# Memory gate and weight products run as threads at the head of the second layer, with features and weights fetched in another order

### Which function is being tuned?

```python
def exterior(p1, p2):                 # 4-vectors -> 6 coordinates, normalised
    parts = [p1[..., i] * p2[..., j] - p1[..., j] * p2[..., i] for i, j in _PAIRS4]
    L = jnp.stack(parts, axis=-1)
    n = jnp.maximum(jnp.linalg.norm(L, axis=-1, keepdims=True), 1e-12)
    return L / n
outer = Jw[..., :, None] * Jw[..., None, :]          # symmetric, 6 x 6
M_all = (shifted cumsum of outer * decay_inv) * decay_fwd
rd_M = einsum('bhti,bhtij->bhtj', rd, M_all)
score_M, score_M2 = sum(rd_M * rd, -1), sum(rd_M * rd_M, -1)
mem_score = (1 - alpha) * score_M + alpha * score_M2
gated = mean over heads of sigmoid(mem_score * mem_scale) * gate
attn_out = (seq_out + gated * mem_val) @ out_w.T + out_b
```

### What was edited?

The block between the layers goes away. Its memory gate and its weight products become threads (`memory`, `fold`) that are braided with `start` of batch 0 in the first chain of the second layer's block. Six of the eight feature transfers are issued inside the first layer, the other two and the gate's at the head of the second layer; the weights come in three pieces that ScalarE issues, and each consumer waits for the piece it needs. In the gate, only the upper half of the symmetric 6 x 6 matrix is scanned (21 scans, not 36); the rest of each row is taken from it by a second product (`ROW_B`), with one row buffer in place of two; the squares go to ScalarE and the sums of squares to TensorE. The names fV0/fV1 and fW0/fW1 change places in the products and their consumers. The two LayerNorms of the second layer are each cut in two slots, so that `JOIN` and `END` grow from 4 to 5 and from 3 to 4.

```diff
+            if i == FEATURES_EARLY:
+                sp.wait_ge(S("zn_ready"), 2 * B)
+                sp.wait_ge(S("feat_out"), 80 * FEATURES_EARLY)
+                for k in range(FEATURES_EARLY):
+                    features(sp, k, S("feat_early"))
...
+        FEATURES_EARLY = 6
+
+        def features(sp, i, loaded):
+
+            sp.dma_start(big[i * H:(i + 1) * H, 0:4096].rearrange("h (m n) -> h m n", m=4),
+                         feat[i + 1].rearrange("m (h c) t -> h m (c t)", h=H)).then_inc(loaded, 16)
...
+            with nc.Block() as block:
+                @block.sync
+                def _(sp):
+                    for i in range(FEATURES_EARLY):
+                        features(sp, i, S("feat_early"))
+                    sp.wait_ge(S("feat_early"), 16 * FEATURES_EARLY)
+            clear_block()
         close_stage()
-        SMs = [SM[0], SM[1], SC]
-        with nc.Block() as block:
-            @block.sync
-            def _(sp):
-                for i in range(B):
-                    sp.dma_start(big[i * H:(i + 1) * H, 0:4096].rearrange("h (m n) -> h m n", m=4),
-                                 feat[i + 1].rearrange("m (h c) t -> h m (c t)", h=H)).then_inc(S("feat_in"), 16)
-                sp.dma_start(Z[:, 0, :], gate_d[1:B + 1].rearrange("b h t -> (b h) t")).then_inc(S("feat_in"), 16)
-                sp.wait_ge(S("feat_in"), 16 * (B + 1))
-                sp.dma_start(arena[:, 0:LAY1_N], lay1).then_inc(S("lay1_in"), 16)
-                sp.wait_ge(S("lay1_in"), 16)
...
-                for s in range(2):
-                    st.post(dve.tensor_tensor(sqs[s], L[s], L[s], ALU.mult))
-                st.settle()
-                for s in range(2):
-                    st.post(dve.tensor_reduce(PR[0][:, s, :], sqs[s].rearrange("p c t -> p t c"), AX.X, ALU.add), S("n2_ready"))
-                dve.wait_ge(S("root_ready"), 1)
...
-                for i in range(6):
-
-                    st.post(dve.tensor_tensor(n2, L[0][:, i, :], wt, ALU.mult))
-                    st.settle()
-                    st.post(dve.tensor_tensor(outer, L[0], bc(n2, 6), ALU.mult))
-                    st.settle()
-                    for j in range(6):
-                        st.post(dve.tensor_tensor_scan(MM[:, j, 1:T + 1], dt_, outer[:, j, :], 0.0, ALU.mult, ALU.add))
-                    st.settle()
-                    if i >= 2:
-                        dve.wait_ge(S("row_summed"), i - 1)
-                    st.post(dve.tensor_tensor(rows_[i % 2], MM[:, :, 0:T], bc(rdp[:, i, :], 6), ALU.mult), S("row_ready"))
...
-                for i in range(6):
-                    fold_pe(pe, 0 if i == 0 else 16 + 3 * (i - 1), 16 + 3 * i)
-                    pe.wait_ge(S("row_ready"), i + 1)
-                    for g in range(3):
-                        ins = pe.matmul(SMs[g][:], ident, rows_[i % 2][:, 2 * g:2 * g + 2, :].rearrange("p c t -> p (c t)"),
-                                        start=i == 0, stop=i == 5)
-                    ins.then_inc(S("row_summed"), 1)
...
-        clear_block()
...
+        folds = [
+            (0, turn_square("memv")), (1, product_square("memv", wide("outw"), square("memv"))), (0, turn_biases()), (3, product_memory_bias()),
+            (0, turn_square("finv")), (0, turn_square("fQ")), (0, turn_square("fK")),
+            (5, product_half("finv", wide("fV1"), T1, 0)), (5, product_half("finv", wide("fV1"), T1, 1)),
+            (5, product_half("finv", wide("fW1"), T2, 0)), (5, product_half("finv", wide("fW1"), T2, 1)),
+            (5, product_square("finv", wide("r1"), T1r[:])),
+            (6, product_half("fQ", wide("fV0"), wide("fV1"), 0)), (6, product_half("fQ", wide("fV0"), wide("fV1"), 1)),
+            (9, product_half("fQ", T1, wide("fV0"), 0)), (9, product_half("fQ", T1, wide("fV0"), 1)),
+            (7, product_half("fK", wide("fW0"), wide("fW1"), 0)), (7, product_half("fK", wide("fW0"), wide("fW1"), 1)),
+            (11, product_half("fK", T2, wide("fW0"), 0)), (11, product_half("fK", T2, wide("fW0"), 1)),
+            (6, product_square("fQ", wide("r1"), square("r1"))),
+            (12, product_square("fQ", [T1r[:, k, :] for k in range(2)], square("fQ"))),
+            (0, turn_back(0, 0)), (0, turn_back(0, 1)), (0, turn_back(1, 0)), (0, turn_back(1, 1)),
+            (24, product_back(0, 0)), (24, product_back(0, 1)), (26, product_back(1, 0)), (26, product_back(1, 1)), (3, product_biases())]
+        FOLDS_FIRST, FOLDS = 4, len(folds)
+
+        def fold_pe(pe, pair):
+
+            for u, (needs, (pe_part, _)) in enumerate(folds):
+                if u == 0:
+                    pe.wait_ge(S("lay1_a"), 16)
+                    pe.wait_ge(S("lay1_b"), 16)
+                if u == FOLDS_FIRST:
+                    pe.wait_ge(S("lay1_c"), 16)
+                for n in range(max(needs - 2, 0), needs):
+                    pe.wait_ge(pair[n % 2].free["act"], n // 2 + 1)
+                bank_of = pair[u % 2]
+                bank_of.fill(pe_part(pe, bank_of.claim(pe)), "act")
+                yield
+
+        def fold_act(act, sa, pair):
+
+            for u, (_, (_, act_part)) in enumerate(folds):
+                bank = pair[u % 2].take(act, "act")
+                pair[u % 2].release(sa, act_part(act, bank), "act")
+                sa.settle()
+                yield
+
+        def bc(ap, n):
+            return ap.unsqueeze(1).broadcast_to([P, n, T])
+
+        MEMORY_LOOP = [[(0, 6, (0, 3)), (0, 6, (3, 6)), "rows"], [(1, 5, (1, 3)), (1, 5, (3, 6)), "rows"], [(2, 4, (2, 6)), "rows"],
+                       [(3, 3, (3, 6)), "rows"], [(4, 2, (4, 6)), "rows"], [(5, 1, (5, 6)), "rows"]]
+        MEMORY = 8 + sum(len(part) for part in MEMORY_LOOP) + 6
+
+        def memory_dve(dve, st):
+
+            sg = small[:, 0:8]
+            tmp = ROW_A[:, 0:3, :]
+
+            def exterior(s, parts):
+                p1, p2 = pl[:, 2 * s], pl[:, 2 * s + 1]
+                for lo, n, at in parts:
+                    dst = LINES[s][:, at:at + n, :]
+                    st.post(dve.tensor_tensor(dst, bc(p1[:, lo, :], n), p2[:, lo + 1:lo + 1 + n, :], ALU.mult))
+                    st.post(dve.tensor_tensor(tmp[:, 0:n, :], p1[:, lo + 1:lo + 1 + n, :], bc(p2[:, lo, :], n), ALU.mult))
+                    st.settle()
+                    st.post(dve.tensor_tensor(dst, dst, tmp[:, 0:n, :], ALU.subtract), S("line_ready"))
+                    st.settle()
+
+            dve.wait_ge(S("feat_in"), 16 * (B + 1 - FEATURES_EARLY))
+            for s in range(2):
...
+            dve.wait_ge(S("root_ready"), 1)
+            st.post(dve.memset(MM[:, :, 0:1], 0.0))
+            st.post(dve.tensor_scalar(roots[1], roots[1], 1e-12, None, ALU.max))
+            st.settle()
+            st.post(dve.reciprocal(roots[1], roots[1]))
+            st.settle()
+            yield
+            st.post(dve.tensor_tensor(LINES[0], LINES[0], bc(roots[1][:, 0, :], 6), ALU.mult))
+            for i in range(6):
+                st.post(dve.scalar_tensor_tensor(RDP[:, 5 - i, :], LINES[1][:, i, :], -1.0 if i in (1, 4) else 1.0, roots[1][:, 1, :],
+                                                 ALU.mult, ALU.mult))
+            st.settle()
+            yield
+            factor = roots[0][:, 0, :]
+            for i, parts in enumerate(MEMORY_LOOP):
+                for part in parts:
+                    if part == "rows":
+                        if i:
+                            dve.wait_ge(S("row_summed"), i)
+                        st.post(dve.tensor_tensor(ROW_A[:, i:6, :], MM[:, i:6, 0:T], bc(RDP[:, i, :], 6 - i), ALU.mult), S("row_ready"))
+                        if i < 5:
+                            st.post(dve.tensor_tensor(ROW_B[:, i:5, :], MM[:, i + 1:6, 0:T], RDP[:, i + 1:6, :], ALU.mult), S("row_ready"))
+                        st.settle()
+                    else:
+                        first, n, (lo, hi) = part
+                        if lo == first:
+                            st.post(dve.tensor_tensor(factor, LINES[0][:, i, :], weights_t, ALU.mult))
+                            st.settle()
+                            st.post(dve.tensor_tensor(OUTER[:, i:6, :], LINES[0][:, i:6, :], bc(factor, n), ALU.mult))
+                            st.settle()
+                        for j in range(lo, hi):
+                            st.post(dve.tensor_tensor_scan(MM[:, j, 1:T + 1], decays, OUTER[:, j, :], 0.0, ALU.mult, ALU.add))
+                        st.settle()
+                    yield
...
+        def memory_act(act):
...
+            for s in range(2):
+                act.wait_ge(S("line_ready"), 3 * (s + 1))
+                act.activation(SQ[1 - s], LINES[s], ACT.Square).then_inc(S("squared"), 1)
+                yield
+                yield
+            act.wait_ge(S("norms_ready"), 1)
+            act.activation(roots[1], two(NORMS), ACT.Sqrt).then_inc(S("root_ready"), 1)
+            yield
...
+        def memory_pe(pe):
+
+            def sums(i):
```

(219 more changed lines are left out.)

327 lines of the change are left out of this document (85 added, 242 removed).

### Where does the old version spend its time?

How to read it: one execution, slowest core, us unless ns; L and a number is a source line. 1 busy time by engine, 2 the same in 40 slices (tenths; PEclk the granted TensorE clock), 3 DMA queues, 4 the chain that set the end, 5 groups by cost and what they waited for, 6 DMA issues and landing times. The chain is left out here.

```text
span 2513.8 us, 38953 instructions
## 1 busy us (share of the span) xinstructions
PE 2165.9 (86%) x13569; PEld 1524.8 (61%) x13637; DVE 1337.5 (53%) x3927; ACT 996.7 (40%) x3145; POOL 365.7 (15%) x639
## 2 busy tenths in 40 slices
PE   8688998998999888978255989999999999999886
PEld 4366666666777656767133555666666666666654
DVE  7246567666444554311195666655665565657332
ACT  3133655654454444523021344544434444434221
POOL 2054244253233240000000000000000000000000
PEclk9668999998999898989577899999999999999888
DMA  8000000002322103447330000000000000000000
GB/s 312 5 9 1 5 10 10 10 10 94 116 87 83 32 29 127 168 175 242 74 128 14 2 10 10 1 10 6 9 6 9 6 5 5 6 5 5 5 1 9
DMA packets 50763, 116.27 MB, mean 46 GB/s; under 512 B 8192, under 2 KB 30464, under 8 KB 46976
## 3 DMA queue, kind: packets, MB, share of 16 engines
q1 hardware_dynamic: 49024, 109.49, 13.0%
q0 software_dynamic: 1536, 4.20, 0.5%
HBM read 90.20 MB, written 23.46 MB: 45 GB/s over the span
## 5 line engine op out<-in xcount | busy, mean ns | idle before, releaser
L702 ACT ACTIVATE PRS<-PT 128x384 f32<-128x384 f32 (+1 forms) x512 | 265.8, 519 | 637.5 <-PE PT L633 637.0
L767 DVE TENSOR_REDUCE negmax<-SM 128x2 f32<-128x512 f32 x432 | 283.9, 687 | 199.2 <-PE SM L596 91.9
L633 PE MATMUL PT<-const_sb,PRS 128*128 128x128 f32 x1664 | 301.8, 298 | 54.1 <-ACT PRS L702 52.3
L717 ACT ACTIVATE PRS<-SM,negmax 128x128 f32<-128x128 f32 x608 | 248.1, 420 | 165.1 <-DVE negmax L767 163.6
L633 PEld LDWEIGHTS PT<-const_sb,PRS 128*128 128x128 f32 x1664 | 200.5, 150 | 148.6 <-issue 96.0
L2783 DVE TENSOR_SCALAR arena<-arena 128x256 bf16<-128x256 bf16 x1024 | 210.6, 283 | 10.4 <-PE SC L2801 9.1
L586 PE MATMUL SM<-haloU,QM 32*128 32x128 f32 (+1 forms) x1056 | 154.7, 354 | 4.4 <-ACT PRS L717 2.6
L2801 PE MATMUL SC<-arena,identb 128*128 128x256 bf16 x1024 | 137.6, 277 | 2.3 <-DVE arena L2783 2.3
L648 PE MATMUL OA<-PRS,big 128*32 128x256 f32 (+1 forms) x1024 | 132.7, 384 | 1.1 <-ACT PRS L702 0.7
L586 PEld LDWEIGHTS SM<-haloU,QM 32*128 32x128 f32 x1056 | 119.1, 202 | 17.5 <-issue 8.2
L717 ACT ACTIVATION_READ_ACCUMULATOR PRS<-SM,negmax 128x1 f32 x608 | 124.1, 204 | 0.0
(11 more groups left out here) (565 smaller groups left out, 4084.1 us busy)
## 6 DMA issues: line engine op xcount, KB each, us to landing
arena<-lay SPq DMA_DIRECT2D x50, 1024.0 KB, 4.9
arena<-lay SPq DMA_DIRECT2D x1, 7700.5 KB, 21.3
rows<-OT SPq DMA_DIRECT2D x2, 3456.0 KB, 31.4
arena<-lay SPq DMA_DIRECT2D x1, 3862.0 KB, 19.6
arena<-rows SPq DMA_DIRECT2D x25, 128.0 KB, 2.7
arena<-lay SPq DMA_DIRECT2D x25, 128.0 KB, 5.6
rows<-arena SPq DMA_DIRECT2D x25, 128.0 KB, 4.4
rows<-OT SPq DMA_DIRECT2D x1, 2432.0 KB, 21.2
```

What stands on the lines that cost most here:

```text
L633: ins = pe.transpose(bank[:, o:o + P], PR[n % 4][:, t, k * P:(k + 1) * P], ident)
L702: act.activation(dst, src, ACT.Copy).then_inc(S("probs_moved"), 1)
L717: ins = act.activation(dst, src, ACT.Exp, bias=negmax[:, h, r:r + 1], accum_out=rsum[:, t, h:h + 1])
L767: st.post(dve.tensor_reduce(negmax[:, ORDER[s], :], two(banks[s % NB]), AX.X, ALU.max, negate=True), S("max_ready"))
```

### How long did it take before?

| | |
|---|---|
| median of 3 runs | 2514.54 us (2514.4 to 2516.37) |
| profiled execution | 2515.65 us, span 2513.8 us |
| mean granted TensorE clock | 0.902 |
| TensorE / VectorE / ScalarE / GpSimd busy | 86% / 53% / 40% / 15% of the span |
| block between the layers | from 1239.6 to 1361.3 us of the span |
| second layer | from 1361.3 us to the end |

### What was expected?

Between the layers a serial path of 150.1 us, not TensorE's total, was taken as the bound; first scores 42 us earlier plus 4 us from a warm first attention gave 2514.5 - 46 = 2468.5 us, predicted as 2468, range 2450 to 2486.

### Did it help?

Change in run time: -1.0%.

The changed kernel took 2490.23 us (median of 4 runs, 2481.69 to 2495.8) where the kernel before took 2515.45 us (2514.4 to 2518.82): ratio 0.9896, interval 0.9862 to 0.993. It is faster, by 25 us, and not by the 46 us forecast; it lies above the stated range. In a second series it took 2489.25 us against 2514.86: 0.9874, interval 0.9836 to 0.9913.

What follows compares the result with a forecast made beforehand.

Steps and rivals of the forecast that it cites:

- the 46 us forecast: Whole kernel: 42 us from earlier first scores plus 4 us from a warm first attention; faster given 0.96.
- the stated range: Whole kernel's time after the change: 2450 to 2486 us, around a prediction of 2468 us.
- a serial path: Between the layers: feature wait, VectorE's gate, then opening, together 150.1 us; laid over each other, first scores 42 us earlier.
- 86 us of work: TensorE in the new head: 61.0 us products and row sums, 19.3 opening, about 6 new sums of squares.
- 10 us before TensorE's first product: Start of the new head: block from 1239.6 us, first weights in by about 1250.
- 12 us of waits after it: New head: some 12 us of waits between the threads, with first scores near 1348 us.
- the early features as a remote risk only: End of first layer: early feature transfers hold up layer 0's last gathers; part of the 2521 us slower case, slower given 0.02.
- its sentence on the slower side: Strongest way to slower: longer joins delay attentions, 48 us over 16, and early features hold up gathers; 2521 us, slower given 0.02.
- the split LayerNorms at nothing: Second layer: the split norms lie where TensorE is 92% busy (990.6 of 1077.4 us), so they were given nothing.
- a cost of 3 us and more for each attention: Second layer, slower case: longer joins (8 batches, two slots each) delay waiting attentions, 48 us over 16; slower given 0.02.
- the warm first attention: Second layer's first attention: TensorE enters warm, where it had 0.81 of its clock for 46.7 us; 4 us gained.

### Why the forecast had the direction and not the size

The measured outcome, 25 us faster where 46 were forecast, is the sum of two gains and one loss. **The main cause is the shorter head of the second layer:** from the start of its block to the first scores it took 122.5 and 126.1 us in two traces, where the block between the layers and the opening of batch 0 had taken 150.1. It takes the threads side by side: with gate, weight products and opening run one after the other the stretch took 160.0 us and the kernel 2523.5 us, 34 us more, and no longer differed from the kernel before (ratio 1.0016, interval 0.9983 to 1.0049). How much of the gain is the overlap that the change added, and how much the smaller gate, is not shown. That run also gives up the overlap of gate and products that the kernel before had, 47.7 us of products in a row, and in it the gate alone took 81.0 us where it had taken 100.0; the estimate for the smaller gate alone in the kernel before is 19 us. In the changed kernel the gate spans 97.4 us, nearly as long as before, since it shares the order with the other threads; the time from its end to the first scores fell from 30.4 to 11.9 us. The second gain is the LayerNorms in two slots: alone, put into the kernel before, they took it from 2518.3 to 2503.7 us. The loss is in the first layer: early feature transfers held up a gather by 11.5 us. The forecast had neither of the last two in its sum, and they nearly cancel; that they do is luck.

**Right: what bounded the stretch.** The forecast said a serial path (19.7 us of features, VectorE 92.5 of 102 us, then the opening at a clock of 0.56), and that laying it over itself pays. It also said that TensorE would hold 86 us of work there and VectorE some 70: they were busy for 85.4 and 70.7 of 122.4 us.

**Wrong in size: the waits in the new head.** The forecast put 10 us before TensorE's first product and 12 us of waits after it, 108 us in all with the 86 us of work. TensorE was idle for 37.0 us, and the head took 122.5 and 126.1. The first product started 14.6 us after the block (1279.0 against 1264.4 us). Two feature transfers and the inputs of two batches were under way with the weights in that time, at a DMA share of 94%; that they held the weights up was not tested. Then TensorE stood 10.1 us ahead of the first row sums of the gate, with products behind them in its order that waited for nothing of the gate, and 6.0 us at the gate's last turn. With eight more products put ahead of the first sums the first of these waits was gone and the head took 116.2 us, with 10.0 us at the last turn in place of 6.0. The Trainium skill, page "PSUM — Partial Sum Buffer", section "Engine vs sequencer instructions", says that matmuls start and complete in program order; this trace agrees: 10.1 us idle at the row sums while later products could have run.

**Wrong: the early features as a remote risk only.** The forecast named them in its sentence on the slower side and left them out of the sum. They were issued 1.1 us ahead of the gather of batch 6. VectorE's add after that gather waited 18.0 us, 6.5 before. Between the fetch and the add the DMA engines were busy 92% at 130 GB/s, against 40% with the features moved behind the gather; there the add again waited 6.5 us, the way to the second layer was 8.0 us shorter, and the kernel took 2474.0 us against 2489.3. The Trainium skill, page "DMA: Bandwidth & Descriptors", section "Issuing engines are not separate DMA queues", says that transfers of the scalar, sync and gpsimd engines run on the same 16 DMA engines and interleave. The trace agrees: features on SyncE's queue, gather on GpSimd's, and the gather late by 11.5 us.

**Wrong: the split LayerNorms at nothing.** The step was that TensorE is 92% busy in that part, and so they give nothing; a cost of 3 us and more for each attention was named as a risk. The share is a mean. With the norms in one slot again, the stretch after the first scores took 1121.3 us and not 1107.2: VectorE waited 14.0 us for GpSimd's roots (0.9 us when split), TensorE was idle for 84.6 us and not 76.2. Its busy time was 5.7 us longer, most of it within the 4.4 us by which busy time differs between kernels with split norms. Most of the difference lies where attention is not overlapped to the full: the first intervals between the ends of attentions went from 60.7 to 57.6 and 47.9 to 43.9 us, the last ones from 55.9 to 54.0 and 89.9 to 86.0; the six hundred us between changed by 4.2. Two intervals grew, by 1.0 and 3.3 us. Put into the kernel before, the split gave 1106.3 where 1124.1 had been. How much of it is the removed wait for the root, and how much the later turn on TensorE, was not told apart.

**Not shown to be a gain of its own: the warm first attention.** 4 us were forecast. From the first scores to the last normaliser of that attention it took 46.8 us before and 43.7 after; but the kernel before with split norms, whose opening ran at a clock of 0.56 as before, took 44.4 us, and the changed kernel with its threads one after the other, whose opening ran at 0.94, took 44.7. So at most a small part of the 3.1 us can come from the clock in the opening.

**Chance.** Ahead of the first layer's transfer of batch 5's gate all kernels have the same instructions, and eight traces reach it between 1181.9 and 1204.6 us, with stretches of TensorE at 1.2 GHz in other places. The steps in the traces add up to about -31 us for the changed kernel without that part (+11, -24 to -28, -17); the medians say -25. The difference is smaller than the spread of that part and is left open.

### What carries over to other kernels?

To learn what an added overlap is worth, put the old order back, not one with less overlap than the kernel had: the run with all threads in a row took 160.0 us where the old order had taken 150.1, though its gate was 19 us shorter. When threads are laid side by side by a fixed order, sum the work of the busiest engine in the stretch, and then walk its order for places where it stands before an instruction of the slow thread with ready work behind: here one such place was worth 6 to 10 us of 122. For a transfer issued early to hide it, look for what else uses the DMA engines at that time: here it was a gather on the critical path, 11.5 us late. And a mean busy share of 92% over 1100 us does not say that a wait taken out is worth nothing: look at the first and last rounds.

### What did the hardware show that was not expected?

The same instructions of the first layer took up to 22.7 us more or less from one execution to the next (transfer of batch 5's gate at 1181.9 to 1204.6 us in eight traces). In the one pair of stretches set side by side the granted clock differs: 22 us at a clock of 1.0 became 30 us at a mean of 0.72, with part of it at 0.5.

Taking both reductions of squares off VectorE (5.4 us) did not give 5.4 us. VectorE ended its squares' inputs and the small work pulled ahead of the root at 1294.8 us and then waited 8.2 us for the root, where it had waited 0.7 us before the change. The squares on ScalarE, 24 matmul records on TensorE (1292.9 to 1299.8 us) and the table load for the root (1.28 us) now follow each other:

```profile
1303.02 0.43 DVE L2535 TENSOR_SCALAR big<-big 128x512 f32<-128x512 f32 x1 [8.21 <-ACT big L2614]
```
